# A scatter-and-gather graph layer: the order of loads, clears and first steps at the start of the kernel

**Profile.** How to read it: one execution, slowest core, us unless ns; L and a number is a source line. 1 busy time by engine, 2 the same in 40 slices (tenths; PEclk the granted TensorE clock), 3 DMA queues, 4 the chain that set the end, 5 groups by cost and what they waited for, 6 DMA issues and landing times.

```text
span 2178.0 us, 55270 instructions
## 1 busy us (share of the span) xinstructions
PE 1820.2 (84%) x15578; PEld 1428.5 (66%) x15578; DVE 1392.6 (64%) x3591; ACT 985.1 (45%) x3870; POOL 1564.9 (72%) x1620
## 2 busy tenths in 40 slices
PE   2877877877798998888979988998987999999396
PEld 1555554554576777777758776777775778777395
DVE  3755555554576667676657766767666777777385
ACT  1644444444444444454454444444444444444166
POOL 1677777777777777777777777777777777777533
PEclk9988888888899899998888999999889999999698
DMA  6433333334555444444444444444444555554263
GB/s 158 104 97 99 88 96 99 88 97 108 132 149 134 120 130 132 120 136 126 122 112 117 137 132 127 121 130 131 122 113 118 132 135 136 134 132 106 60 161 101
DMA packets 301315, 261.05 MB, mean 120 GB/s; under 512 B 124313, under 2 KB 250476, under 8 KB 301240
## 3 DMA queue, kind: packets, MB, share of 16 engines
q1 hardware_dynamic: 231367, 198.82, 35.8%
q0 software_dynamic: 50048, 52.95, 7.5%
q10 hardware_dynamic: 19825, 8.39, 1.7%
HBM read 183.09 MB, written 76.88 MB: 119 GB/s over the span
## 4 chain that ended last, share of the span: by engine, by line
POOL 52%; issue 20%; PE 17%; DMA 4%; ACT 2%; DVE 2%; POOLq 1%; DVEq 0%; ACTq 0%; SPq 0%
POOL scattered_rows L508 52%; DMA scattered_rows<-rows,slot 4%; PE bank L651 4%; PE bank L627 3%; PE bank L606 2%; PE bank L614 1%; PE bank L620 1%; ACT rows L753 1%; PE bank L589 1%; PE bank L597 1%; PE bank L587 1%; PE bank L575 1%; PE bank L604 1%; PE bank L572 0%; PE bank L573 0%
## 5 line engine op out<-in xcount | busy, mean ns | idle before, releaser
L508 POOL DMA_INDIRECT scattered_rows<-rows,slot x1564 | 1514.8, 969 | 528.2 <-issue 460.4
L920 DVE TENSOR_REDUCE slot<-bank 128x4 uint32<-128x396 f32 x391 | 221.9, 567 | 513.8 <-DMA scattered_rows<-rows,slot 475.8
L733 ACT COPY edT<-bank 128x256 f32<-128x256 f32 x391 | 145.4, 372 | 622.5 <-PE bank L597 615.0
L627 PEld LDWEIGHTS bank<-back_all,index_f 128*128 128x128 f32 x2940 | 387.4, 200 | 46.3 <-issue 31.7
L753 ACT ACTIVATE rows<-rows 128x64 f32<-128x64 f32 x1564 | 411.7, 337 | 0.1
L627 PE MATMUL bank<-back_all,index_f 128*128 128x65 f32 x2940 | 378.5, 278 | 21.3 <-DVE acc L957 21.0
L737 ACT COPY xg<-bank 128x256 f32<-128x256 f32 x391 | 145.6, 372 | 447.1 <-PE bank L614 428.3
L606 PE MATMUL bank<-W2d,h 128*128 128x128 f32 x1564 | 311.3, 327 | 0.0
L620 PE MATMUL bank<-edT,W1d 128*128 128x256 f32 x782 | 293.4, 460 | 1.5 <-ACT edT L733 1.5
L572 PE MATMUL bank<-hot,drop_own 128*128 128x396 bf16 x391 | 140.8, 360 | 162.4 <-DVE slot L920 161.4
L928 DVE TENSOR_TENSOR rows<-bank,xg 128x256 f32<-128x256 f32 x391 | 164.2, 420 | 167.0 <-ACT xg L737 164.2
(11 more groups left out here) (113 smaller groups left out, 2781.4 us busy)
## 6 DMA issues: line engine op xcount, KB each, us to landing
ed<-in_edge_attr SPq DMA_DIRECT2D x390, 128.0 KB
rel_all<-relative_dst SPq DMA_DIRECT2D x195, 256.0 KB
back_all<-scattered_rows SPq DMA_DIRECT2D x294, 165.0 KB, 3.5
scattered_rows<-rows,slot POOLq DMA_INDIRECT x1564
scattered_rows<-zero SPq DMA_DIRECT2D x33, 396.0 KB, 5.0
index_i<-scattered_rows SPq DMA_DIRECT2D x98, 132.0 KB, 2.1
win<-in_x SPq DMA_DIRECT2D x391, 32.0 KB
scattered_rows<-zero ACTq DMA_DIRECT2D x5, 693.0 KB, 14.8
```

The lines of the kernel that those rows point to most:

```text
L508: nc.gpsimd.indirect_dma_start(out=rows_dram[:, :], out_offset=bass.IndirectOffsetOnAxis(ap=slot[:, v, j:j + 1], axis=0), in_=rows[:, v, j ...
L627: m = pe.matmul(psSums[u % 2][:, 0:ACC], pick0[:, u % PR, k, :], back0[:, u, k, 0:ACC], start=(k == 0), stop=(k == CAP[c] - 1))
L920: nc.vector.tensor_reduce(slot[:, u, :], psRank[:, 0:J * NBK].rearrange("p (j b) -> p j b", j=J), AX.X, ALU.max).then_inc(slot_ready, 1)
```

**Starting point.**

| | before |
|---|---|
| median of 3 runs | 2180.4 us (2178.9 to 2181.67) |
| the profiled execution: time, span | 2180.98 us, 2178.0 us |
| busy GpSimd (POOL) | 1564.9 us, 72% |
| busy TensorE (PE) | 1820.2 us, 84% |
| busy VectorE (DVE) | 1392.6 us, 64% |
| busy ScalarE (ACT) | 985.1 us, 45% |
| moved by DMA | 261.05 MB, mean 120 GB/s |

**Task.**

```python
hidden = jnp.tanh(edge_attr @ W1 + b1) @ W2 + b2        # 200000 edges x 64
msg  = x[dst] * hidden                                  # dst is sorted
attn = jnp.exp(msg @ coef)
num  = jax.ops.segment_sum(msg * attn, src, num_segments=12500)
den  = jax.ops.segment_sum(broadcast(attn), src, num_segments=12500)
out  = layernorm(x + jnp.where(den > 0, num / den, num))  # 12500 x 64
```

**Modification.** SyncE no longer waits for memsets before its first loads. It loads the first 128 groups of src alone, the dst of steps 0 and 1 and the first eight window bases, and starts step 0; the rest of the indices follows from step 3 on. The clears of part 0 move from ScalarE's queue at the start to SyncE's queue in steps 4 to 10, in half as many, longer pieces; the full slots of the last block are cleared in step 1. GpSimd waits for this one clear before its first scatter and for all clears before the scatter of step 12, where VectorE and TensorE also stop to take a count. The memset of acc moves from GpSimd to VectorE, in seven pieces in steps 8 to 14. Steps 0 and 1 have an order of their own on TensorE, VectorE and ScalarE, so that the rows of step 0 are made within step 1. The cut diff:

```diff
-    CLEARS = (5, BODIES[1] - 2) + tuple(p[2] for p in PLANS[:PARTS - 2])
-    ZP = 64
+    CLEARS = (6, BODIES[1] - 2) + tuple(p[2] for p in PLANS[:PARTS - 2])
+    ZP = 32
     LAG = 2
+    EARLY = 12
+    CLEAR_AT = EARLY - 8
+    BASES = 8
+    SOON = 32
...
                           zero[:, 0:rest].rearrange("p (a f) -> p a f", a=1).to_broadcast([ZP, n, rest])).then_inc(zeroed[0], 16)
-            if b + n == NB:
-                eng.dma_start(region[NB - 1, 0:FULL[0] * ROW].rearrange("(p f) -> p f", p=ZP), zero[:, 0:FULL[0] * ROW // ZP]).then_inc(zeroed[0], 16)
+
+        def clear_first_last(eng):
+
+            region = rows_dram[0:PART[1], :].rearrange("(b r) f -> b (r f)", b=NB)
+            eng.dma_start(region[NB - 1, 0:FULL[0] * ROW].rearrange("(p f) -> p f", p=ZP), zero[:, 0:FULL[0] * ROW // ZP]).then_inc(zeroed[0], 16)
...
 
-            sp.wait_ge(memset_done, 2)
-            for idx, tile, done in ((src, src4, src_in), (dst, dst4, dst_in)):
+            sp.dma_start(src4[:, 0, :], src[0:P * GE].rearrange("(p e) -> p e", e=GE)).then_inc(src_in, 16)
+            sp.dma_start(first_dst[:, :], dst[0:2 * GE].rearrange("(a e) -> a e", a=1).to_broadcast([P, 2 * GE])).then_inc(first_dst_in, 16)
+            with nc.allow_non_contiguous_dma(reason="8 numbers"):
+                sp.dma_start(base_raw[0:1, 0:BASES], dst[0:BASES * GE].rearrange("(g e) -> e g", e=GE)[0:1, :]).then_inc(base_raw_in, 16)
+
+            def load_rest():
                 whole = (GT - 1) * P * GE
-                sp.dma_start(tile[:, 0:GT - 1, :], idx[0:whole].rearrange("(t p e) -> p t e", p=P, e=GE)).then_inc(done, 16)
-                sp.dma_start(tile[0:GREST, GT - 1, :], idx[whole:(NG - 1) * GE].rearrange("(p e) -> p e", e=GE)).then_inc(done, 16)
-                sp.dma_start(tile[GREST:GREST + 1, GT - 1, 0:EL], idx[(NG - 1) * GE:E].rearrange("(p e) -> p e", p=1)).then_inc(done, 16)
-
-            sp.dma_start(dst4[GREST:GREST + 1, GT - 1, EL:GE], dst[E - (GE - EL):E].rearrange("(p e) -> p e", p=1)).then_inc(dst_in, 16)
-
-            with nc.allow_non_contiguous_dma(reason="391 numbers"):
-                sp.dma_start(base_raw[0:1, 0:NG - 1], dst[0:(NG - 1) * GE].rearrange("(g e) -> e g", e=GE)[0:1, :]).then_inc(base_raw_in, 16)
-                sp.dma_start(base_raw[0:1, NG - 1:NG], dst[(NG - 1) * GE:(NG - 1) * GE + 1].rearrange("(a e) -> a e", a=1)).then_inc(base_raw_in, 16)
-            sp.wait_ge(rel_ready, 1)
-            sp.dma_start(rel_dram.rearrange("(t p) e -> p t e", p=P), rel[:, :, :]).then_inc(rel_out, 16)
-            sp.wait_ge(base_ready, 1)
+                sp.wait_ge(rest_padded, 2)
+                for idx, tile, done in ((src, src4, src_rest_in), (dst, dst4, dst_rest_in)):
+                    sp.dma_start(tile[:, 1:GT - 1, :], idx[P * GE:whole].rearrange("(t p e) -> p t e", p=P, e=GE)).then_inc(done, 16)
+                    sp.dma_start(tile[0:GREST, GT - 1, :], idx[whole:(NG - 1) * GE].rearrange("(p e) -> p e", e=GE)).then_inc(done, 16)
+                    sp.dma_start(tile[GREST:GREST + 1, GT - 1, 0:EL], idx[(NG - 1) * GE:E].rearrange("(p e) -> p e", p=1)).then_inc(done, 16)
+
+                sp.dma_start(dst4[GREST:GREST + 1, GT - 1, EL:GE], dst[E - (GE - EL):E].rearrange("(p e) -> p e", p=1)).then_inc(dst_rest_in, 16)
...
                 r = u % RING
+                if isinstance(s, int) and s == 0:
+                    sp.dma_start(ed[0:np_, r, :], edge[0:GE, :].rearrange("(p j) f -> p (j f)", j=J)).then_inc(ed_in[r], 16)
+                    sp.wait_ge(base_ready, 1)
+                if isinstance(s, int) and s == BASES:
+                    sp.wait_ge(base_ready, 2)
                 if r == 0:
 
                     n = min(RING, NG - s) if isinstance(s, int) else RING
                     step.bases = nc.values_load_multi_w_load_instructions(
                         base_row[0:1, bass.ds(s, n)], engines=[mybir.EngineType.SP], min_val=0, max_val=LAST_WINDOW)[1]
                 late(sp, edT_made, s - RING + 1)
-                sp.dma_start(ed[0:np_, r, :], edge[bass.ds(s * GE, np_ * J), :].rearrange("(p j) f -> p (j f)", j=J)).then_inc(ed_in[r], 16)
+                if not (isinstance(s, int) and s == 0):
+                    sp.dma_start(ed[0:np_, r, :], edge[bass.ds(s * GE, np_ * J), :].rearrange("(p j) f -> p (j f)", j=J)).then_inc(ed_in[r], 16)
                 late(sp, x_made, s - RING + 1)
                 sp.dma_start(win[:, r, :], x[bass.ds(step.bases[r], P), :]).then_inc(win_in[r], 16)
-                if isinstance(s, int) and s == 1:
+                if isinstance(s, int) and s == 0:
+                    sp.dma_start(dst4[:, 0, :], dst[0:P * GE].rearrange("(p e) -> p e", e=GE)).then_inc(dst_in, 16)
+                if isinstance(s, int) and s == 3:
+                    with nc.allow_non_contiguous_dma(reason="383 numbers"):
+                        sp.dma_start(base_raw[0:1, BASES:NG - 1], dst[BASES * GE:(NG - 1) * GE].rearrange("(g e) -> e g", e=GE)[0:1, :]).then_inc(base_rest_in, 16)
+                        sp.dma_start(base_raw[0:1, NG - 1:NG], dst[(NG - 1) * GE:(NG - 1) * GE + 1].rearrange("(a e) -> a e", a=1)).then_inc(base_rest_in, 16)
+                    sp.wait_ge(rel_ready, 1)
+                    sp.dma_start(rel_dram[0:P, :], rel[:, 0, :]).then_inc(rel_out, 16)
                     sp.wait_ge(rel_out, 16)
-                if u % 2 == 1 or last:
+                if isinstance(s, int) and s == 15:
+                    sp.wait_ge(rel_ready, GT)
+                    sp.dma_start(rel_dram[P:GT * P, :].rearrange("(t p) e -> p t e", p=P), rel[:, 1:GT, :]).then_inc(rel_out, 16)
+                if isinstance(s, int) and s == STARTS[1]:
+                    sp.wait_ge(rel_out, 32)
+                if (u % 2 == 1 or last) and not (isinstance(s, int) and s == 1):
 
 
                     e0, n = (s, 1) if last else (s - 1, 2)
                     sp.dma_start(rel_all[:, r // 2, 0:n * GE],
                                  rel_dram[bass.ds(e0, n), :].rearrange("g e -> (g e)").rearrange("(a e) -> a e", a=1).to_broadcast([P, n * GE])).then_inc(rel_in[r // 2], 16)
 
-            sp.wait_ge(iotas, 4 + PARTS)
-
             def steps(s, u, i, middle):
                 step(s, u, i, middle)
+                if isinstance(s, int) and s == 1:
+                    sp.wait_ge(iotas, 3 + PARTS)
+                    clear_first_last(sp)
+                if isinstance(s, int) and s == 3:
+                    load_rest()
+                if isinstance(s, int) and CLEAR_AT <= s < CLEAR_AT + 7:
+                    clear_first(sp, (s - CLEAR_AT) * (NB // 7), NB // 7)
                 if isinstance(s, int) and STARTS[1] <= s < STARTS[1] + NF:
                     load_nodes(s - STARTS[1])
...
-            nc.gpsimd.memset(zero[:, :], 0.0).then_inc(iotas, 1)
             nc.gpsimd.iota(iota_i[:, :], [[1, P]], base=0, channel_multiplier=0).then_inc(iotas, 1)
             nc.gpsimd.iota(part_i[:, :], [[1, 1]], base=0, channel_multiplier=1).then_inc(iotas, 1)
             for c in range(PARTS):
                 nc.gpsimd.iota(start_i[0:1, c, :], [[CAP[c] * P, NBK]], base=PART[c], channel_multiplier=0).then_inc(iotas, 1)
-            nc.gpsimd.memset(ed[:, :, :], 0.0).then_inc(iotas, 1)
-            nc.gpsimd.memset(xres[:, NB - 1, :], 0.0)
-            nc.gpsimd.memset(acc[:, :, :], 0.0).then_inc(acc_cleared, 1)
+            nc.gpsimd.memset(zero[:, :], 0.0).then_inc(iotas, 1)
 
             def step(s, u, i, middle):
                 if isinstance(s, int) and s < 2:
                     return
 
                 v = (u - 2) % UNROLL
-                if isinstance(s, int) and s - 2 in STARTS:
+                if isinstance(s, int) and s == 2:
+                    pool.wait_ge(zeroed[0], 16)
+                if isinstance(s, int) and s - 2 == EARLY:
+                    pool.wait_ge(zeroed[0], 16 * (CLEARS[0] + 2))
+                if isinstance(s, int) and s - 2 in STARTS[1:]:
...
+                    pe.wait_ge(matrices_in, 16 * 4)
+                    first_layer()
+                    pe.wait_ge(consts, 2)
+                    begin_part()
+                    rank()
+                    return
+                if isinstance(s, int) and s == 1:
+                    pe.wait_ge(b2_ready, 1)
+                    second_layer()
+                    x_rows()
+                    count_rest_of_last()
+                    rank()
+                    turn_edges()
+                    first_layer()
+                    return
+                if have_prev:
+                    count_rest_of_last()
+                if isinstance(s, int) and s in STARTS:
+                    begin_part()
+                if isinstance(s, int) and s == EARLY:
+                    pe.wait_ge(early_counted, 1)
+                if have:
+                    rank()
+                    turn_edges()
+                middle()
+                if have_prev:
+                    second_layer()
+                    x_rows()
+                if have:
```

(173 more changed lines are left out.)

104 lines of the change are left out of this document (62 added, 42 removed).

**After the run.** The edit saved 1.1% of the run time.

The changed kernel takes 2156.97 us (median of four, 2156.54 to 2157.34) against 2179.75 us for the kernel before on the same chip: ratio 0.9894, 95% interval 0.9877 to 0.9911. That is 22.8 us less, inside the predicted range, where 30 us less were forecast.

What follows compares the result with a forecast made beforehand. The prediction took GpSimd's scatters to bound the kernel, so an earlier start sets an earlier end: 34 us gained at the first scatter less 4 us of later waits gives 30 us, hence 2150.5 us, range 2141 to 2166.

Steps and rivals of the forecast that it cites:

- Once started, GpSimd practically never waits, and it ends when its start lets it: GpSimd's scatters: only 67.8 us of gaps are waits for rows, 51.7 before the first scatter; an unchanged tail follows.
- The clears filled the queues from 10 to about 37 us: Start of the kernel before: clears of part 0 delayed x to 37.22 us and TensorE's step 0 to about 44.
- The first scatter at 26, 34 us earlier: Start of the changed kernel: TensorE's first step near 10 us, first scatter at 26 us, a gain of 34 us.
- quarter of the indices: First load at the start: the change was said to begin with one quarter of the indices, without memsets ahead.
- GpSimd has four finished steps, some 20 us of work, before step 4 can hurt; I charge 4 us: Steps 4 to 10: clears and remaining indices share one queue, about 6 MB; GpSimd's stock of rows limits the loss to 4 us.
- The count in step 12 stalls TensorE briefly: Step 12: the count holds TensorE up briefly; counted among the costs for which 4 us in all were charged.
- the memset of acc on VectorE: VectorE takes over this memset; named among the costs for which 4 us in all were charged.
- The way to a slower end, all 6 MB in GpSimd's way: Shared queue: 6 MB at 158 GB/s take 38 us, losing the gain of 34; about 2184 us; chance of slower 0.03.

**Why the prediction was right on the whole, and where it missed.**

The main cause of the measured 22.8 us: GpSimd, which issues 1,564 scatters back to back and sets the end, starts its first scatter at 22.93 us instead of 60.22, and gives 12.1 us of that back in a single wait (12.44 us, where 0.30 is the usual gap). Taking only the clears of part 0 off the front brought 24.7 us at the first scatter and a ratio of 0.9892, as much as the whole change (0.9894): the other parts of the change gained 12.6 us more at the start, and the wait took as much back. Putting only the clears back into the changed kernel, with the weight matrices behind them on ScalarE's queue, cost 22.4 us at the first scatter and left a gain of 7 us (2174.3 against 2181.3 us); with the matrices ahead of the clears the first scatter came at 35.9 instead of 45.3 us, and the kernel took 2169.1 us (against 2182.4).

- "Once started, GpSimd practically never waits, and it ends when its start lets it": right. In the kernel after, every gap from the ninth scatter on is the usual 0.30 us, and a tail of 126.8 us follows the last scatter, 127.4 before.
- "The clears filled the queues from 10 to about 37 us" and held step 0 back: right, and measured both ways as above. With the clears alone moved, TensorE began step 0 at 20.5 instead of 44.2 us. But the way went through the weight matrices rather than through x, which the prediction names. Before step 0 the kernel before lets TensorE wait for the four matrix loads, which stand behind the clears on ScalarE's queue. x was there at 37.22; the last matrix load was issued only at 40.60 and takes 3.3 to 3.5 us to land in that trace, which gives the 44.16 at which TensorE began. With the clears put back into the changed kernel, x was split at 21.0 us, and TensorE waited 26.6 us for W2, until 33.0. The last matrix load in the timeline of the kernel before:

```profile
40.60 0.62 ACTq L725 DMA_DIRECT2D W2d<-in_L_gnn_W  x1
```

- "The first scatter at 26, 34 us earlier": it came at 22.93, 37.3 us earlier. TensorE began step 0 at 9.22, near the forecast of 10, and the first scatter followed 13.7 us later instead of 16. The small first load (a third of src, not the "quarter of the indices" of the prediction; no term of its sum uses that), the missing memsets and the new order of steps 0 and 1 together add the 12.6 us between 35.5 us (clears alone moved) and 22.9, of which 11.3 are TensorE's earlier start (20.50 to 9.22); these three were not taken apart.
- "GpSimd has four finished steps, some 20 us of work, before step 4 can hurt; I charge 4 us": this is the step that failed. The loss after the start was 14.0 us, 12.1 of it in one wait. When the late transfer began to hurt, GpSimd had two finished steps, 10 us of work. The thing that came late was not the indices that VectorE awaits in step 4 but the windows of x of steps 4 and 5, which it splits as a pair in step 3, ahead of the last operations on step 2's message. They landed at 39 us for two reasons. The first the prediction does not have: SyncE stood 10.4 us, until 26 us, for two memsets that VectorE does only at the end of step 2, while the DMA engines moved 87 GB/s. The second it has, one queue for clears and indices, but not that the windows stand in it too: the indices and a clear went out around the windows at 224 GB/s. With the two memsets done before step 0 the wait was gone and the kernel took 2146.4 us; with the windows put ahead of indices and clears it took 2146.2 us; with the clears alone put two steps later the wait fell to 7.8 us and the time to 2152.9 us, all three against 2181.3 us of the kernel before on the same chip.
- "The count in step 12 stalls TensorE briefly", and the memset of acc on VectorE: no gap of GpSimd answers to either; the rows made ahead covered them.
- The way to a slower end, all 6 MB in GpSimd's way: did not happen. The indices and the first clear were in its way at step 2; the other six clears, behind the windows on the queue, brought no further wait of GpSimd.

The sum was 34 - 4 = 30 us; measured, at GpSimd's last scatter, 37.3 - 14.0 = 23.3. Two errors of opposite sign partly cancelled, so that the total came nearer than its terms. Without the wait the kernel would have taken some 2145 us, below the forecast of 2150.5: an estimate, the ratio 0.984 of the two kernels without it times 2179.75.

The Trainium skill, page "DMA: Bandwidth & Descriptors", section "Queues, rings and completion order", says that each DMA engine consumes a queue's descriptors in ring order. The trace agrees: the second of the two windows, issued at 32.6 us behind indices and a clear, could be split at 39.0, and with the windows ahead of both, the second issued at 23.3 us, they were split at 27.5. The section "Issuing engines are not separate DMA queues" of the same page says that transfers started by different engines share the same 16 DMA engines and interleave. The trace agrees here too: with the clears on ScalarE's queue, SyncE's first two windows, the second issued at 12.41 us, could be split at 21.00, 8.6 us later; in the changed kernel it was 2.5 us later (8.45 to 10.96).

**What to carry to other kernels.**

Where one engine issues without a pause from its first instruction to its last, its start sets the end: count how many finished pieces of work it holds when the next late transfer can reach it, and follow each in-order engine line by line to the first operation that stands behind that transfer. Bulk loads belong in a stretch in which the queue is idle, or behind the small loads that the next steps need; an in-order queue that waits for a semaphore ahead of a bulk load delays every small load after it. Test a change of several parts by its largest part alone: here it was worth as much as the whole, because what the other parts gained at the start was lost again in one wait. And look which load behind a bulk transfer is awaited last: here it was the small weight matrices, not x.

**What the runs showed of the hardware.**

An engine that issues DMAs while the DMA engines are busy throughout spends its own time on it. With the clears at the front (DMA share 1.00 from 10 to 30 us), the timeline shows four clears taking ScalarE 10.40 us to issue, and the DMAs that SyncE issued from 8 to 24 us taking 1.8 to 2.1 us each, where the same loads took 0.34 to 0.49 in the changed kernel. ScalarE's next work, behind these clears and the four matrix loads, waited 20.37 us:

```profile
6.54 10.40 ACTq L389 DMA_DIRECT2D scattered_rows<-zero  x4
...
10.24 1.98 SPq L437 DMA_DIRECT2D ed<-in_edge_attr  x1
...
26.54 0.37 ACT L835 COPY edT<-bank 128x256 f32<-128x256 f32 x1 [20.37 <-issue]
```

A conversion at the start of VectorE's work in the kernel before lasted until a memset of GpSimd ended (8.62 and 8.54 us). Its timeline:

```profile
3.14 5.40 POOL L496 MEMSET acc<- 128x6370 f32 x1
...
5.63 2.99 DVE L842 CAST iota_n<-iota_i 128x128 f32<-128x128 int32 x1
```

The same in the kernel after, where that memset is gone and a short one of GpSimd ends at 2.67 us:

```profile
1.20 0.23 DVE L948 CAST iota_n<-iota_i 128x128 f32<-128x128 int32 x1
...
1.53 1.23 DVE L950 TENSOR_SCALAR ident<-iota_n,part 128x128 f32<-128x128 f32 x1
...
1.81 0.86 POOL L534 MEMSET zero<- 32x924 f32 x1
```

The conversion takes 2.99 us beside the memset and 0.23 without it; ident, 0.29 us in the kernel before, takes 1.23 and ends 0.1 us behind the short memset. The Trainium skill, page "SBUF — State Buffer", section "SBUF: two separate sides", says that VectorE and GpSimd share one pair of ports as an exclusive lock: a GpSimd instruction, or one of VectorE in a two-port mode, that starts first holds it for its whole length, and the other waits. The ends of these operations agree; no run isolates it, and the trace does not show in which mode they ran.

In the wait of the changed kernel, TensorE stood for 12.5 us, and the granted clock of the stretch from 30 to 40 us was 0.50, the lower level of 1.2 GHz; it was 0.83 in the next 10 us and 1.00 in the 20 after. Part of GpSimd's wait is this clock's. From the split of the late windows to the scaling of step 2's rows on ScalarE the changed kernel took 5.40 us (38.98 to 44.38), with 4.57 us of TensorE work at a granted clock of 0.59; with the windows put ahead the same stretch took 3.83 us (27.54 to 31.37), with 3.27 us at 1.00. So the way from the windows to the rows was 1.6 us longer, and 1.3 us of that is TensorE's slower work.
